# Warm-ups on a tile of their own, scores of four heads at a time in one sequence, and new instruction orders

### Which function is being tuned?

```python
x = L0_attn_y
xn = _layernorm(x)
s = _L0_attn_ref(xn, ...)          # 16 heads of 64, softmax(q k^T / 8) v, projection 1024 -> 128
g = _silu(_L0_ffn_ref(xn, ...))    # relu(xn w1 + b1) w2 + b2, width 512
x = x + s * g
xn = _layernorm(x)
s = _L1_attn_ref(xn, ...)          # 16 heads of 8; weights are alpha * sign(W)
g = _silu(_L1_ffn_ref(xn, ...))    # ternary W_fc, exact gelu, layernorm over 512, ternary W_proj
x = x + s * g
return x
```

### What does the change do?

`WARM_BANK`'s matmuls read a part of `probs_t` that VectorE sets to 1.0, instead of `ident`, which GpSimd builds. There are 13 warm-ups instead of 21: the first eight wait for that memset alone, the ninth waits for the statistics of the first rows (`stat0`), and none is left between the first products. TensorE's wait for the constants moves from its start to just ahead of `x0`. In item 2, `ss` and `sx` take four heads and four banks per step, so there are four steps of each in place of eight; item 3 keeps pairs. All four order lists are new. The lists are cut below to their parts that matter most.

```diff
+WARM_FIRST = 8
-SCORED = {2: 2, 3: 2}
-FLIPPED = {2: 2, 3: 2}
+SCORED = {2: 4, 3: 2}
+FLIPPED = {2: 4, 3: 2}
...
 TENSOR_ORDER = """
-warm0@ warm1@ warm2@ warm3@ warm4@ warm5@ warm6@ warm7@ warm8@ warm9@ warm10@ warm11@ warm12@ warm13@ warm14@ warm15@
-warm16@ warm17@ x0@0 qk0_0@1 warm18@ warm19@ warm20@ qk0_1@2 qk0_2@3 v0_0@4 sc0_0@56 sc0_1@70 v0_2@1 f0_1@2 qk0_3@3
+warm0@ warm1@ warm2@ warm3@ warm4@ warm5@ warm6@ warm7@ warm8@ warm9@ warm10@ warm11@ warm12@ x0@0 qk0_0@1 qk0_1@2
+qk0_2@3 v0_0@4 sc0_0@56 sc0_1@70 v0_3@1 f0_1@2 qk0_3@3 pt1@4 qk0_6@6 pt2@7 pt0@2 f0_0@5 sc0_2@14 sc0_3@70 r0_0@3
...
-pt25@5 r1_1@2 k2_0@1 pt28@6 k2_1@7 pt27@3 h2_0@5 r1_2@0 h2_1@2 pt29@1 pt26@6 pt24@4 q2_1@3 sc1_7@27 pv1_2@5 ss2_3@64
-ss2_1@03 o1_0@1 pt31@5 ss2_0@23 ss2_2@67 pt30@4 ap0@5 w2@0 ht2_0@6 sh2_1@4 r1_3@7 pv1_3@5 ss2_7@03 ss2_6@47 ht2_1@6
-o1_1@ sh2_0@2 sx2_2@57 sx2_3@40 ut1@6 z2@1 sx2_1@37 sx2_0@25 sh2_3@6 pw2_1@4 sx2_7@03 sx2_6@17 x3@6 pw2_0@2 k3_0@5
-h3_1@4 ss2_4@03 ss2_5@67 ab2_0@2 q3_0@1 h3_0@5 pw2_3@3 q3_1@4 k3_1@7 w3@2 sh2_2@1*1/5 ss3_3@65 ss3_1@34 ss3_2@02
-sx2_4@71 sx2_5@62*6/5 ss3_0@15*1/1 sh3_1@7 pw2_2@0*0/1 sx3_3@24 sx3_2@61 ss3_6@75 sh3_0@0 ab2_1@3 ss3_7@26 sx3_1@70
+pt24@7 r1_1@6 q2_1@5 sc1_7@14 pv1_2@7 ss2_1@6523 o1_0@0 pt31@7 ss2_0@3461 pt30@2 ap0@7 w2@5 sh2_1@4 ht2_0@7 r1_3@2
+pv1_3@5 ss2_3@1627 ht2_1@3 o1_1@ sx2_1@4516 sh2_0@3 ut1@7 z2@0 sx2_0@6231 sh2_3@7 pw2_1@5 sx2_3@4602 x3@7 pw2_0@3
+k3_0@1 q3_0@5 ss2_2@0472 h3_0@3 h3_1@6 pw2_3@1 w3@5 q3_1@0 sh2_2@2 k3_1@4 ab2_0@3 sx2_2@7651 ss3_3@20 ss3_2@43*4/2
...
+        unread = probs_t[:, 0, 0, 0:P]
...
             def warm_up(n):
-                pe.wait_ge(const_ready, 2)
-                return pe.matmul(psum[:, WARM_BANK, 0:P], ident[:, :], ident[:, :], start=True, stop=True)
+                if n == WARM_FIRST:
+                    pe.wait_ge(*done("stat0"))
+                return pe.matmul(psum[:, WARM_BANK, 0:P], unread, unread, start=True, stop=True)
...
-            pe.wait_ge(const_ready, 4)
+            pe.wait_ge(unread_ready, 1)
             for name in tensor_names:
+                if name == "x0":
+                    pe.wait_ge(const_ready, 4)
...
         @block.vector
         def _(dve):
+            dve.memset(unread, 1.0).then_inc(unread_ready, 1)
+
```

More of the change, by code:

```diff
@@ L31 @@
 TENSOR_ORDER = """
-warm0@ warm1@ warm2@ warm3@ warm4@ warm5@ warm6@ warm7@ warm8@ warm9@ warm10@ warm11@ warm12@ warm13@ warm14@ warm15@
-warm16@ warm17@ x0@0 qk0_0@1 warm18@ warm19@ warm20@ qk0_1@2 qk0_2@3 v0_0@4 sc0_0@56 sc0_1@70 v0_2@1 f0_1@2 qk0_3@3
-pt1@4 qk0_7@6 pt2@1 pt0@7 f0_0@2 sc0_2@54 sc0_3@30 r0_0@7 qk0_4@1 z0@2 v0_3@7 pt7@5 pt5@0 pt4@2 x1@4 v0_1@7 pt3@5
-qk0_6@3 pt6@2 r0_1@0 qk0_5@7 sc0_4@51 sc0_6@02 pv0_1@3 pv0_0@7 sc0_7@65 sc0_5@43 pt8@1 f1_0@7 pt13@0 qk1_4@2 o0_0@1
-v1_1@7 pt11@0 pt9@4 pt10@3 qk1_5@6 pt12@0 r0_2@7 pt15@5 qk1_0@3 r0_3@4 pt14@0 qk1_1@7 pv0_2@5 pv0_3@4 sc1_1@03
@@ L37 @@
-sc1_0@75 o0_1@ qk1_3@4 pt19@0 qk1_2@3 ut0@2 v1_2@7 pt17@1 v1_3@5 r1_0@0 f1_1@2 sc1_2@73 sc1_3@14 z1@5 cut0@0 x2@2
-pt20@3 qk1_6@7 pt23@5 pt16@4 q2_0@0 pt21@3 pt18@2 qk1_7@5 pt22@1 v1_0@4 sc1_4@23 sc1_6@71 sc1_5@60 pv1_1@4 pv1_0@3
-pt25@5 r1_1@2 k2_0@1 pt28@6 k2_1@7 pt27@3 h2_0@5 r1_2@0 h2_1@2 pt29@1 pt26@6 pt24@4 q2_1@3 sc1_7@27 pv1_2@5 ss2_3@64
-ss2_1@03 o1_0@1 pt31@5 ss2_0@23 ss2_2@67 pt30@4 ap0@5 w2@0 ht2_0@6 sh2_1@4 r1_3@7 pv1_3@5 ss2_7@03 ss2_6@47 ht2_1@6
-o1_1@ sh2_0@2 sx2_2@57 sx2_3@40 ut1@6 z2@1 sx2_1@37 sx2_0@25 sh2_3@6 pw2_1@4 sx2_7@03 sx2_6@17 x3@6 pw2_0@2 k3_0@5
@@ L42 @@
-h3_1@4 ss2_4@03 ss2_5@67 ab2_0@2 q3_0@1 h3_0@5 pw2_3@3 q3_1@4 k3_1@7 w3@2 sh2_2@1*1/5 ss3_3@65 ss3_1@34 ss3_2@02
-sx2_4@71 sx2_5@62*6/5 ss3_0@15*1/1 sh3_1@7 pw2_2@0*0/1 sx3_3@24 sx3_2@61 ss3_6@75 sh3_0@0 ab2_1@3 ss3_7@26 sx3_1@70
-sx3_0@14 pw3_1@5 sh3_3@6 ss3_4@02 ss3_5@47 ht3_1@3 sx3_7@56 pw3_0@1 sx3_6@27 sh3_2@4 ht3_0@6 ab3_0@5 sx3_5@01 sx3_4@37
-pw3_3@4 z3@2 pw3_2@6 at2@0 ab3_1@7*1/3 ut3@3 y2@4 at3@1*0/2 ut2@2*0/1 y3@6*0/2
+warm0@ warm1@ warm2@ warm3@ warm4@ warm5@ warm6@ warm7@ warm8@ warm9@ warm10@ warm11@ warm12@ x0@0 qk0_0@1 qk0_1@2
@@ new lines @@
+qk0_2@3 v0_0@4 sc0_0@56 sc0_1@70 v0_3@1 f0_1@2 qk0_3@3 pt1@4 qk0_6@6 pt2@7 pt0@2 f0_0@5 sc0_2@14 sc0_3@70 r0_0@3
+v0_2@2 z0@5 qk0_7@1 x1@2 pt7@7 v0_1@3 pt5@0 pt4@5 qk0_4@4 r0_1@7 pt6@0 pt3@6 qk0_5@5 sc0_6@70 sc0_4@46 pv0_0@3 pv0_1@2
+sc0_7@51 sc0_5@64 pt13@3 pt8@0 pt9@2 v1_0@7 o0_0@3 qk1_5@4 pt10@0 pt15@2 v1_1@6 pt14@7 r0_2@1 qk1_1@5 r0_3@0 qk1_4@2
+pt11@6 pt12@1 qk1_0@7 pv0_2@0 pv0_3@5 sc1_1@61 sc1_0@70 o0_1@ v1_3@5 pt19@6 qk1_3@2 ut0@1 qk1_2@7 pt17@3 f1_0@6 r1_0@0
+f1_1@5 sc1_3@12 sc1_2@30 z1@7 qk1_7@6 cut0@5 v1_2@2 pt16@7 pt20@0 x2@4 qk1_6@3 pt18@5 pt22@2 pt23@7 pt21@1 q2_0@4
@@ new lines @@
+sc1_4@52 sc1_6@73 sc1_5@14 pv1_1@0 pv1_0@5 pt25@2 k2_0@1 pt27@6 h2_1@7 pt29@4 h2_0@5 r1_2@3 k2_1@1 pt28@2 pt26@4
+pt24@7 r1_1@6 q2_1@5 sc1_7@14 pv1_2@7 ss2_1@6523 o1_0@0 pt31@7 ss2_0@3461 pt30@2 ap0@7 w2@5 sh2_1@4 ht2_0@7 r1_3@2
+pv1_3@5 ss2_3@1627 ht2_1@3 o1_1@ sx2_1@4516 sh2_0@3 ut1@7 z2@0 sx2_0@6231 sh2_3@7 pw2_1@5 sx2_3@4602 x3@7 pw2_0@3
+k3_0@1 q3_0@5 ss2_2@0472 h3_0@3 h3_1@6 pw2_3@1 w3@5 q3_1@0 sh2_2@2 k3_1@4 ab2_0@3 sx2_2@7651 ss3_3@20 ss3_2@43*4/2
+ss3_1@02*0/5 ss3_0@54 sh3_1@7 pw2_2@3 sx3_2@61 ss3_7@05 sx3_3@74 sh3_0@3 ss3_4@26 ss3_6@07 sx3_1@43*4/1 pw3_1@1
@@ L46 @@
+sx3_0@57 ss3_5@40 sh3_3@3 ab2_1@2 ht3_0@1 sx3_6@50 sx3_7@73 ht3_1@4 sh3_2@6 pw3_0@3 sx3_4@10 sx3_5@67 pw3_3@2 z3@5
+pw3_2@3 at2@4 ab3_0@0 ab3_1@6 y2@1 ut3@2 at3@7*0/2 ut2@5 y3@3*0/3
 """.split()
 SCALAR_ORDER = """
-wsh0 xh0 wsh1 wvh0 wvh1 qh0_0 qh0_1 qh0_2 wlh0 wsh3 wsh2 vc0_0 ex1 ex2 ex0 qh0_3 pc1 ex3 sg3 pc0 fc0_0 sg2 sg1 ex4 ex7
-ex5 vc0_3 ex6 pc4 pc5 qh0_4 pc3 qh0_6 pc6 qh0_5 xh1 qh0_7 th0 absp0 sg0 ex8 sum0 sum1 ex9 ex12 ex13 pc8 fc1_0 pc13
-ex10 ex11 ex14 ex15 pc10 pc9 rc0_2 pc15 qh1_0 pc14 qh1_1 qh1_4 ex18 ex19 ex16 ex17 qh1_2 qh1_3 vc1_2 pc17 vc1_3 fc1_1
@@ L52 @@
[L52 to L55, removed]
+wsh0 xh0 wsh1 wvh0 wvh1 qh0_0 qh0_1 qh0_2 wlh0 wsh2 wsh3 vc0_0 ex1 ex2 ex0 vc0_3 qh0_3 ex3 sg2 absp0 sg1 fc0_0 ex4 ex6
@@ new lines @@
+rc0_0 ex7 ex5 xh1 qh0_6 sum1 pc5 pc4 qh0_4 pc6 pc3 sum0 qh0_5 sg0 qh0_7 sg3 th0 ex9 ex8 ex13 ex12 ex11 pc9 ex10 ex15
+ex14 vc1_1 rc0_2 qh1_1 rc0_3 pc11 pc12 qh1_0 qh1_4 ex18 ex19 ex16 ex17 vc1_3 qh1_3 qh1_2 pc17 rc1_0 fc1_0 fc1_1 qh1_5
+ex23 ex21 ex20 th1 vc1_2 ex22 xh2 qh1_6 pc22 pc23 rw2_0 qh1_7 ex24 ex25 ex26 ex28 ex27 ex29 ge2_1 ge2_0 rw2_3 pc24
+rc1_1 rw2_2 pc28 rc1_2 ex31 ex30 pc31 pc30 wc2 hh2_0 rc1_3 hh2_1 es39 es38 es37 es36 es32 es33 es34 es35 bc2_1 es46
+xh3 es44 es47 es45 th2 rw3_0 ge3_0 ge3_1 wc3 bc2_3 rw3_2 rw3_3 es42 es40 es41 es43 bc2_2 es52 es54 es55 es53 es50 es51
@@ L56 @@
+bc3_1 es48 es49 hh3_0 es63 es61 es62 hh3_1 es60 bc3_0 es57 es58 es56 es59 zr3 th3 bc3_2 tc2 gc3
 """.split()
 VECTOR_ORDER = """
[L59 to L67, removed]
+mask0 stat0 var0 hb0 xn0 wsl0 xl0 wsl1 wvl0 stat1 ql0_0 ql0_1 ql0_2 mx1 mx2 mx3 mx0 fc0_1 var1 pc1 pc2 ql0_3 iv0_0 pc0
@@ new lines @@
+mx4 mx6 mx7 vc0_2 mx5 xn1 zr0 mean0 iv0_1 pc7 ql0_6 scale0 rc0_1 ql0_4 vc0_1 xl1 ql0_5 mx9 ql0_7 mx8 mx13 gt0 ac0_0
+mx12 ac0_1 mx11 pc13 pc8 mx10 mx15 vc1_0 mx14 iv0_2 pc10 iv0_3 pc15 pc14 ql1_1 ql1_0 ac0_2 ac0_3 mx18 mx19 mx16 ql1_4
+sb0 mx17 us0 pc19 upd0 iv1_0 stat2 ql1_3 var2 ql1_2 xn2 mx23 mx21 mx20 mx22 zr1 ql1_5 cutc0 under1 pc16 gt1 tern1 xl2
+pc18 ql1_6 pc21 under0 pc20 mx24 mx25 mx27 mx26 mx28 mx29 ql1_7 iv1_1 tern0 ac1_0 iv1_2 rw2_1 pc25 pc29 pc27 hs2_1
+pc26 hs2_0 hv2 mx31 mx30 ac1_1 ac1_2 ms39 ms36 ms38 hn2_0 ms37 ms33 iv1_3 apc0 ms35 ms34 hn2_1 hl2_0 ms32 sa2_1 ac1_3
@@ L68 @@
+ms44 ms45 hl2_1 ms47 us1 ms46 sa2_0 upd1 wp0 stat3 sb1 var3 zr2 sa2_3 xn3 xl3 bc2_0 rw3_1 ms40 ms43 ms41 ms42 hs3_0
+hs3_1 sa2_2 hv3 nm2_0 ms55 ms54 ms52 ms53 ms50 ms48 sa3_1 ms49 ms51 ms62 hn3_0 sa3_0 ms63 ms61 ms60 ms56 hn3_1 ms59
+sa3_3 ms58 ms57 hl3_0 gt2 sa3_2 nm2_1 hl3_1 bc3_3 gt3 nm3_0 nm3_1 us2 tc3 upd2 us3 upd3
 """.split()
 POOL_ORDER = """
-zero0 bvc0 rstd0 wvl1 wll0 wsl3 wsl2 rstd1 wd0_0 wd0_1 wd0_2 wd0_3 wd1_0 rstd2 lnb0 wd1_1 tp2_0 st2_0 wd1_2 tp2_1
-st2_1 tp2_3 st2_3 hr2 tp2_2 st2_2 hw2_0 wd1_3 hw2_1 rstd3 tp3_1 st3_1 st3_0 tp3_2 st3_2 hr3 tp3_3 st3_3 hw3_1 hw3_0
@@ L73 @@
-xb3
+zero0 bvc0 rstd0 wvl1 wll0 wsl3 wsl2 rstd1 wd0_0 wd0_1 wd0_2 wd0_3 wd1_0 rstd2 lnb0 tp2_0 st2_0 wd1_1 wd1_2 tp2_1
+st2_1 tp2_3 st2_3 hr2 tp2_2 st2_2 hw2_0 wd1_3 hw2_1 rstd3 tp3_1 tp3_0 st3_1 st3_0 tp3_2 st3_2 tp3_3 st3_3 hr3 hw3_0
+hw3_1 xb3
 """.split()
@@ L276, in gated_blocks @@
         const_ready = sem("const_ready")
+        unread_ready = sem("unread_ready")
         table_ready = sem("table_ready")
```

### Where does the old version spend its time?

The page is one execution under the profiler, slowest core; times in us unless marked ns, Lnnn a source line. Parts: engine busy times, 40 slices in busy tenths (PEclk is TensorE's granted clock), DMA queues, the critical chain, the costliest instruction groups (busy, mean ns, idle before and its releaser), DMA issues.

```text
span 133.9 us, 4452 instructions; the slowest of 8 cores (132.6 to 133.9 us)
## 1 busy us (share of the span) xinstructions
PE 126.2 (94%) x1246; PEld 100.8 (75%) x1246; DVE 106.5 (80%) x249; ACT 104.4 (78%) x291; POOL 42.0 (31%) x53
## 2 busy tenths in 40 slices
PE   3989999999999999999999999999999989998990
PEld 3979799897698967988987796777656765656670
DVE  1517999978955576998999899999977989987272
ACT  2318999999998943999999999761599995888820
POOL 6604571010000300012036088653021689330040
PEclk9999999999999999999999999999999999999999
DMA  3999970000000000000000000000000000000002
GB/s 104 210 329 311 287 251 11 0 5 0 5 0 2 0 7 0 5 0 0 2 5 5 5 0 0 2 5 0 0 7 0 0 0 5 0 10 0 0 0 78
DMA packets 2902, 5.53 MB, mean 41 GB/s; under 512 B 320, under 2 KB 1216, under 8 KB 2880
## 3 DMA queue, kind: packets, MB, share of 16 engines
q1 hardware_dynamic: 2448, 4.20, 10.4%
q10 hardware_dynamic: 432, 1.07, 3.1%
HBM read 5.00 MB, written 0.26 MB: 39 GB/s over the span
## 4 chain that ended last, share of the span: by engine, by line
PE 87%; ACT 4%; issue 3%; DVE 3%; POOL 1%; DVEq 0%; ACTq 0%; POOLq 0%
PE psum L542 11%; PE psum L518 11%; PE psum L507 10%; PE psum L473 6%; PE psum L693 5%; PE psum L597 4%; PE psum L491 3%; PE psum L495 3%; PE psum L492 3%; PE psum L659 3%; PE psum L572 3%; PE psum L680 2%; PE psum L467 2%; PE psum L468 2%; PE psum L469 2%
## 5 line engine op out<-in xcount | busy, mean ns | idle before, releaser
L862 ACT ACTIVATE probs<-psum,neg_max 128x256 f32<-128x256 f32 x64 | 29.6, 488 | 0.5 <-PE psum L518 0.3
L1087 DVE TENSOR_REDUCE neg_max<-psum 128x2 f32<-128x512 f32 x32 | 20.6, 684 | 4.1 <-ACT probs L862 2.7
L1099 DVE TENSOR_REDUCE max_wide<-psum 128x2 f32<-128x512 f32 x32 | 20.3, 680 | 0.0
L868 ACT ACTIVATE probs_t<-psum 128x512 f32<-128x512 f32 x32 | 17.0, 606 | 2.8 <-PE psum L680 2.7
L518 PE MATMUL psum<-ident,probs 128*128 128x128 f32 x128 | 17.9, 274 | 0.0
L403 POOL TENSOR_TENSOR inv_wide<-row_inv,ones 128x256 f32<-128x256 f32 x8 | 5.0, 622 | 39.3 <-DVE row_inv L1105 27.2
L518 PEld LDWEIGHTS psum<-ident,probs 128*128 128x128 f32 x128 | 14.4, 141 | 1.7 <-issue 0.9
L542 PE MATMUL psum<-probs_t,v_rows 128*32 128x256 f32 x256 | 14.8, 381 | 0.1
L800 ACT ACTIVATE probs_t<-psum 128x512 f32<-128x512 f32 x23 | 13.3, 616 | 1.5 <-PE psum L518 1.5
L862 ACT ACTIVATION_READ_ACCUMULATOR probs<-psum,neg_max 128x1 f32 x64 | 14.1, 220 | 0.0
L542 PEld LDWEIGHTS psum<-probs_t,v_rows 128*32 128x32 f32 x256 | 8.0, 110 | 5.4 <-issue 0.3
(11 more groups left out here) (202 smaller groups left out, 324.6 us busy)
## 6 DMA issues: line engine op xcount, KB each, us to landing
qk_rest_sb<-qk_rest SPq DMA_DIRECT2D x2, 256.0 KB, 7.2
wv_raw<-wv ACTq DMA_DIRECT2D x1, 512.0 KB, 7.1
wo_t<-wo SPq DMA_DIRECT2D x1, 512.0 KB, 9.9
wqk_xt<-wqk_t SPq DMA_DIRECT2D x1, 512.0 KB, 11.5
wqk_x<-wqk_rows SPq DMA_DIRECT2D x1, 512.0 KB, 12.3
wide_rows<-rows SPq DMA_DIRECT2D x1, 320.0 KB, 9.9
qk_first_sb<-qk_first ACTq DMA_DIRECT2D x1, 274.0 KB, 3.1
x_rows<-y SPq DMA_DIRECT2D x2, 128.0 KB, 5.0
```

What stands on the lines that cost most here:

```text
L862: last = act.activation(probs[:, h % RP, t, :], src[:, t * TOKENS:(t + 1) * TOKENS], ACT.Exp, bias=neg_max[:, h % RM, t:t + 1], accum_out= ...
L868: act.activation(to, src, ACT.Exp).then_inc(free, 1)
L1087: dve.tensor_reduce(neg_max[:, h % RM, :], src.rearrange("p (t k) -> p t k", t=TILES), AX.X, ALU.max, negate=True).then_inc(own, 1)
L1099: dve.tensor_reduce(max_wide[:, unit1(i, u) % 2, :, at], src.rearrange("p (t k) -> p t k", t=TILES), AX.X, ALU.max, negate=True).then_inc( ...
```

### How fast was the old version?

| What | Before |
|---|---|
| median of 3 runs | 136.44 us (136.1 to 136.46) |
| the profiled execution's own time | 135.73 us |
| its span, slowest core | 133.9 us (cores 132.6 to 133.9) |
| TensorE (PE) busy | 126.2 us, 94% |
| VectorE (DVE) busy | 106.5 us, 80% |
| ScalarE (ACT) busy | 104.4 us, 78% |
| GpSimd (POOL) busy | 42.0 us, 31% |
| chain that ended last | PE 87%, ACT 4%, issue 3%, DVE 3%, POOL 1% |
| warm-ups (line 473) | 42 records, two for each of the 21 |
| maxima of the second block (line 1099) | 32, VectorE, 680 ns each |
| copies of transposed probabilities on ScalarE (line 800) | 23, 616 ns each |
| weight pieces `qk_rest` on the SP queue | issue of the first at 1.49 us, median 7.2 us to landing |

### What did the forecast say?

The prediction took the opening, where the change acts first, to be bound by TensorE's own program order. It summed 136.44 - 2.2 - 0.3 + 0.4 = 134.3 us, with 132.7 to 136.2 us 8 times in 10.

### Faster or slower?

Change in run time: -1.2%.

Against the kernel before (136.44 us, 136.1 to 136.71, 5 executions) the change was measured at a ratio of 0.9875 (95% interval 0.9836 to 0.9915), which is 136.44 x 0.9875 = 134.7 us. The median of all five is 136.74 us. Run again unaltered, the kernel gave a ratio of 1.0043 (1.0015 to 1.0071) over 12 executions. The change makes the typical core faster and the slowest of eight cores no faster. Both need explaining.

The account below looks back on a forecast made before the run.

Parts of the forecast that it names:

- 2.2 us gained in the opening: Opening: eight warm-ups without the identity matrix, five after the statistics, none between first products; third product from 12.3 to about 10.1 us.
- 0.3 us by groups of four: Second layer, sequence 2 scores: four row strips side by side save TensorE 1.8 us, but busy VectorE leaves 0.3 us.
- 0.4 us lost to their banks: Second layer scores: a group holds four of eight banks until four maxima of 0.68 us are through; 0.4 us of waits.
- the second piece of weights: Opening: expected to arrive at about 8.7 us, so not all of the 2.5 us earlier transpose and 0.67 us stays.
- nothing waits for long: Opening: statistics that the next five warm-ups wait for start at 3.81 us, last 0.49 us; last warm-up ends near 6.4 us.
- The new orders were counted as nothing: New orders: about 2.4 us more for VectorE, 2.6 us less for ScalarE; TensorE is packed there, so no gain counted.
- half the time for eight matmuls: Second layer scores: with four row strips side by side, eight matmuls take about 0.22 us instead of 0.45 us.
- The other side: Four-bank groups stop TensorE behind VectorE's maxima over 2.7 us, loaded VectorE eats the opening's gain: 137.0 us; slower: chance 0.11.

### Why was the prediction partly right?

The forecast was 134.3 us against a measured 134.7 us, by a sum of 2.2 us gained in the opening, 0.3 us by groups of four, and 0.4 us lost to their banks. Its direction and size agree with the first ratio, 0.9875, which rests on the two fastest of five executions. They don't agree with the typical execution: the median of the five was 136.74 us, and in 12 more the same kernel was at 1.0043 times the kernel before (1.0015 to 1.0071). That the number came out is luck to this extent. The shorter opening is the main cause of both outcomes: it makes the cores whose input rows land early about 2.4 us faster (130.6 to 131.4 us where before had 132.6 to 133.9 us), and it lays open the cores whose rows land late, which take up to 136.2 us.

- **The main cause of the gain.** TensorE no longer works through 18 warm-ups up to 7.9 to 9.1 us while the normalised rows lie ready at about 6.5 us, and three more between the first products are gone. On a core with early rows the first transpose moved from 8.95 to 7.16 us and the first value product from 13.12 to 10.69 us. That is 2.4 us, against 2.2 us predicted, and two errors cancel in it: the transpose was to start 2.5 us earlier and starts 1.8 us earlier, and about 1.0 us was held back for the second piece of weights, whose high part was taken at 7.95 us and held up nothing. Such cores have spans of 130.6 to 131.4 us, where the eight cores of before had 132.6 to 133.9 us. The first measurement's gain of 1.25% comes from two executions in which the slowest core happened to stay at 132.5 and 133.5 us.
- **The step that failed: "nothing waits for long".** This was said of the warm-ups that wait for the first rows' statistics, and read from one core, where these started at 3.81 us. The load lands differently on each core: the statistics started at 5.5 to 7.2 us on 27 of 72 profiled cores. The old warm-ups hid that; the new ones end too soon or wait for it. A late core starts its first transpose at 8.4 to 10.1 us, so it gains little or nothing, and TensorE has then paused for 1.0 to 2.9 us. On 11 of 17 such cores with the new opening as it stands it ran the first products at half rate, and took 5.1 to 5.4 us from the transpose to the first values where 3.5 us is normal. The other six took 3.5 to 3.8 us after pauses of 1.0 to 2.9 us, so the pause makes the slow products likely, not certain. The lateness alone doesn't bring them: of cores whose statistics started between 5.7 and 6.2 us, 9 of 11 had them behind 13 warm-ups, none of 5 behind 18. The Trainium skill, TensorE: Matmul & The Clock Gate, Part 1, says that the throttled state is the default and activity releases it; the traces agree (products 0.21 us apart after the pause, 0.12 us otherwise). The metric is the slowest of eight cores, and with about 3 of 8 late there is nearly always one. With only the new opening put into the kernel before, the ratio was 1.0075 (1.0036 to 1.0113). With 18 warm-ups in a row instead, which run to about 8 us, and with seven more idle transposes later on, it was 0.9874 (0.9818 to 0.9930), or 0.990 with two slower executions counted in.
- **The new orders were counted as nothing.** In the first block that held: from the first values to the second block's first score step most cores with the new orders take 70.2 to 70.6 us, and before they took 70.3 to 70.5 us. In the second block the orders, with the groups of four, gain and lose. From the first values to the end a core without a fall of the clock takes 0.6 us less, 120.2 against 120.8 us. But at 105 to 115 us TensorE is less busy, 3.23 of 4 us in the thinnest stretch against 3.60 us before, and on 14 of 40 profiled cores the granted clock then fell to 0.5, the lower of its two levels, somewhere between 108 and 121 us, for about 1.05 us. With the old orders it fell there on none of 16. Seven more idle transposes in those pauses ended the falls (none on 16 cores), and the ratio went from 1.0043 to 1.0014, a step within the intervals. With the old opening put back on the new orders the ratio was 1.0073 (1.0040 to 1.0107). There TensorE stood 0.93 us on every core waiting for VectorE, one of whose operations took 1.26 us instead of 0.17 us beside one of GpSimd's that had begun just before it.
- **Groups of four: 0.3 us gained, 0.4 us lost.** This term was mis-sized: they gain about 0.5 us in all. With pairs put back alone the cores without a fall took 49.9 to 50.1 us from the first score step to the end, with fours 49.5 to 49.8 us; the whole kernel with pairs was at 1.0055 (1.0020 to 1.0090), where so small a step can't be told. The 0.4 us of waits for banks don't show: in the traces of the changed kernel TensorE never waits for the maxima of the second block. The argument for the gain, half the time for eight matmuls, didn't hold: a step of four takes 0.51 us for eight matmuls, and so do most neighbouring pair steps. But some pair steps take 0.73 to 0.88 us for eight, and those are shortened.
- **The other side.** The forecast of 137.0 us named VectorE and the banks. In most executions the time was indeed near that, 137.0 us by the median of the repeat, but by late rows and the clock. Behind the first transpose, no trace of the changed kernel has TensorE waiting for VectorE for more than 0.4 us in one place.

How much of the repeat's 1.0043 is the late rows and how much the late fall of the clock isn't parted exactly; 43% of the cores had a low mean clock in all, and 22% with the late fall gone.

### What carries over to other kernels?

Before tightening a wait, read it on every core: where a metric is the slowest of eight, filler that looks wasted on one core may be what hides another core's late load. If a pause of TensorE can't be avoided at a point that varies, keep idle work running until the latest likely end of it, and look at the granted clock and the spacing of matmuls on all cores. And judge a change by enough executions when its cores spread more than before: two gave 0.9875, twelve more gave 1.0043.

### What did the hardware show that was not expected?

- The same first load of 128 KB landed so that its reader started between 3.8 and 7.2 us, and within one launch as far apart as 4.1 and 7.2 us, and the cores that are late change from run to run.
- The warm-ups became fast at different moments: 13 of them, begun at 1.47 us without a pause, ended anywhere from 6.1 to 7.5 us. The Trainium skill, TensorE: Matmul & The Clock Gate, says in Part 1 that the number of slow matmuls at a start varies from run to run; these spreads agree.
- A granted clock of 1.00 isn't proof of full speed near the start. One core of the unaltered kernel's repeat (135.5 us) and one of the kernel with seven more idle transposes (135.4 us) have no low clock in the records there, yet their products are 0.21 us apart up to 14.9 us. The Trainium skill, TensorE: Matmul & The Clock Gate, warns in Part 1 that the trace's clock events have been seen to be unreliable and should be checked otherwise; the spacing did so here.
- A few hundredths of a microsecond decided over 1.1 us. A VectorE operation on 128x2 elements took 1.26 to 1.30 us on all 24 cores on which a GpSimd operation of 1.28 us had begun 0.01 to 0.05 us before it, and it ended with that operation. On the 48 cores where VectorE's began first, it took 0.17 us.
